# A third order for the list of steps of a two-FFN-plus-attention kernel, with the zero fill moved into the attention part and the idle matmuls taken out

## What was changed

The list is replaced by another order of the same steps. In it `fill` stands among the steps of attention block 1, and the `heat` steps are gone, as is the code for them. Most steps move by some places on some engine; no step is added, and no instruction other than the idle matmuls is removed. After this each line number of the code below line 963 is smaller by 11, and above it by 1.

```diff
-W.0 stats.f1.0 W0.0 bias.A norm.f1.0 stats.f1.1 W0.1 W.1 stats.f1.2 xl.f1.0 stats.f1.3 norm.f1.1 xT.f1.0.C heat.-1.0 heat.-1.1
...
-low.30 low.31 down.29 up.32 xb.33 yt.28 down.30 xb.34 yt.29 fill low.32 gather.f1.1.0 shift.f1.2 yt.30 up.33 down.31 down.32
...
+stats.f1.0 W0.0 W.0 norm.f1.0 stats.f1.1 W0.1 stats.f1.2 norm.f1.1 route_consts xT.f1.0.C W.1 xl.f1.0 W.2 stats.f1.3 gate.f1.0.D
...
+kt.1.2 ksum.1 fill top1.f1.3 Qf.1.0 Qf.1.1 Qf.1.2 kt.1.3 Qf.1.3 oT.0 den.1.0 xl.att.2 comb.f1.3 K.2.0 K.2.1 fstat.f1.3 den.1.1
...
-                elif kind == "heat":
-
-                    n, _ = a
-                    if n >= 0:
-                        pe.wait_ge(kxT_ready, n + 1)
-                        for _ in range(4):
-                            nc.tensor.matmul(psB[:, 1, :], W[:, 0, 0, 0, 0:P], W[:, 0, 1, 0, :], start=True, stop=True)
-                    else:
-                        for _ in range(6):
-                            nc.tensor.matmul(psB[:, 1, 0:P], ident[:, :], ident[:, :], start=True, stop=True)
```

More of the change, by code:

```diff
@@ L70 @@
[L70 to L77, removed]
@@ L83 @@
[L83 to L90, removed]
@@ L91 @@
[L91 to L111, removed]
@@ L112 @@
-finish.f2.2 fstat.f2.3 finish.f2.3 down.69 accT.f2.C
+stats.f1.0 W0.0 W.0 norm.f1.0 stats.f1.1 W0.1 stats.f1.2 norm.f1.1 route_consts xT.f1.0.C W.1 xl.f1.0 W.2 stats.f1.3 gate.f1.0.D
+bias.A norm.f1.2 up.0 xl.f1.1 logits.f1.0 xT.f1.1.C up.1 gate.f1.1.D top.f1.0.0 xl.f1.2 top.f1.0.1 norm.f1.3 Wl.1 top.f1.0.2
+Wl.2 xT.f1.2.C low.0 top.f1.0.3 up.2 logits.f1.1 xl.f1.3 W.3 gate.f1.2.D xT.f1.3.C up.3 gate.f1.3.D soft.f1.0 logits.f1.2 low.1
+low.2 W.4 logits.f1.3 probsT.f1.D top.f1.1.0 down.0 top.f1.1.1 top.f1.1.2 pb.f1 top.f1.1.3 exp.f1.0 up.4 fill1 exp.f1.1 consts
@@ new lines @@
+scatter.f1.0 down.1 Wl.3 scatter.f1.1 low.3 W.5 wv route.f1.1.D up.5 up.6 scatter.f1.2 mix.1 table.f1 scatter.f1.3 scatter.f1.4
+low.4 Wl.4 scatter.f1.5 down.2 scatter.f1.6 scatter.f1.7 mix.3 down.3 slots.f1.1 scatter.f1.8 scatter.f1.9 low.5 Wl.5 wvT.0.C
+up.7 up.8 down.4 wo W.6 down.5 scatter.f1.10 down.6 up.9 up.10 down.7 down.8 low.6 mix.5 low.7 wvT.1.C low.8 Wl.6 mix.7 low.9
+up.11 scatter.f1.11 VW.0.C down.9 picks W.7 low.10 low.11 mix.9 down.10 VW.1.C up.12 down.11 prep VW.2.C W.8 Wl.7 up.13 up.14
@@ new lines @@
+low.12 W.9 VW.3.C down.12 down.13 mix.11 up.15 Wl.8 low.13 bvwo.0.C mix.13 Wl.9 low.14 low.15 down.14 xb.16 bvwo.1.C down.15
+shift.f1.0 xb.17 up.16 mix.15 xb.18 fstat.f1.0 low.16 accT.f1.C up.17 xb.19 up.18 down.16 xb.20 low.17 low.18 kbias up.19 xb.21
+yt.16 low.19 down.17 finish.f1.0 up.20 xb.22 up.21 low.20 down.18 yt.17 stats.att.0 down.19 xb.23 up.22 yt.18 low.21 xb.24
+low.22 yt.19 up.23 gather.f1.1.0 down.20 down.21 norm.att.0 xb.25 yt.20 up.24 soft.f1.1 low.23 down.22 xT.att.0.C xl.att.0 yt.21
@@ new lines @@
+kv.0.3 top1.f1.1 gather.f1.2.1 gs.0 finish.f1.1 den.0.0 stats.att.1 denz.0 kvout.0 den.0.1 G.0 z.0.0 z.0.1 norm.att.1 xT.att.1.A
+z.0.2 gather.f1.2.2 out.0.0 z.0.3 K.1.0 gather.f1.2.3 shift.f1.3 qz.0.0 gather.f1.3.0 qz.0.1 K.1.1 xl.att.1 out.0.1 out.0.2
+top1.f1.2 K.1.2 gather.f1.3.1 K.1.3 qz.0.2 kv.1.0 kv.1.1 outc.0 out.0.3 qz.0.3 Kf.1.0 Q.1.0 Q.1.1 comb.f1.2 Q.1.2 Kf.1.1 kt.1.1
+fstat.f1.2 kv.1.2 Kf.1.2 finish.f1.2 gather.f1.3.2 stats.att.2 gather.f1.3.3 norm.att.2 Q.1.3 kv.1.3 Kf.1.3 xT.att.2.A kvout.1
```

36 lines of the change are left out of this document (29 added, 7 removed).

## What the kernel has to compute

```python
x = x + 0.5 * ffn(layernorm(x))        # f1
x = x + attn(layernorm(x))             # att
x = x + 0.5 * ffn(layernorm(x))        # f2

# ffn: 8 experts of 128 -> 512 -> 128, the two best per token
logits = (x @ gate_w + gate_b) / 0.9;  keep the top 2;  softmax over them
h = gelu(einsum('bsd,edf->bsef', x, w1) + b1)
out = einsum('bse,bsed->bsd', gate_probs, einsum('bsef,efd->bsed', h, w2) + b2)
out = layernorm(out) * ln_g + ln_b

# attn: linear attention, 16 heads of 64, for each block of 512 tokens
qm, km = elu(q) + 1, elu(k) + 1
kv = einsum('nshd,nshm->nhmd', km, v)
z  = 1 / (einsum('nlhd,nhd->nlh', qm, km.sum(1)) + 1e-6)
y  = einsum('nlhd,nhmd,nlh->nlhm', qm, kv, z)
out = einsum('nlhm,hmf->nlf', y, wo) + bo
```

## Where the time went without the edit

| | us |
|---|---|
| median of 3 runs (lowest, highest) | 521.59 (517.3, 523.05) |
| profiled execution, its own time | 521.3 |
| its span, first to last instruction | 519.6 |
| busy in the span: PE, DVE, ACT, POOL | 428.5, 364.4, 276.8, 172.3 |
| mean granted TensorE clock | 0.929 |

### Its profile

The page is one execution under the profiler, slowest core; times in us unless marked ns, Lnnn a source line. Parts: engine busy times, 40 slices in busy tenths (PEclk is TensorE's granted clock), DMA queues, the critical chain, the costliest instruction groups (busy, mean ns, idle before and its releaser), DMA issues.

```text
span 519.6 us, 8106 instructions
## 1 busy us (share of the span) xinstructions
PE 428.5 (82%) x2599; PEld 338.0 (65%) x2599; DVE 364.4 (70%) x790; ACT 276.8 (53%) x560; POOL 172.3 (33%) x253
## 2 busy tenths in 40 slices
...
GB/s 186 72 219 239 173 107 120 209 234 163 285 223 296 381 48 36 9 22 17 26 1 1 2 42 0 0 37 42 170 224 236 221 233 170 76 89 97 79 20 40
DMA packets 50815, 62.92 MB, mean 121 GB/s; under 512 B 7771, under 2 KB 36820, under 8 KB 50774
## 3 DMA queue, kind: packets, MB, share of 16 engines
...
## 4 chain that ended last, share of the span: by engine, by line
PE 30%; issue 24%; DVE 15%; POOL 14%; DMA 6%; ACT 6%; SPq 2%; ACTq 0%; POOLq 0%; DVEq 0%
POOL sorted L1587 6%; POOL g L1602 4%; PE psA L703 4%; PE psA L705 4%; PE psA L704 4%; PE psB L703 3%; PE psB L704 3%; PE psB L705 3%; DMA results<-yb 2%; PE psC L963 2%; DVE bst L1189 2%; DMA sorted<-wvT 2%; DVE hh L1361 2%; PE psC L780 1%; PE psB L914 1%
## 5 line engine op out<-in xcount | busy, mean ns | idle before, releaser
L1364 DVE TENSOR_TENSOR hl<-hid,hh 128x1024 fp32r<-128x1024 f32 x70 | 86.0, 1233 | 11.7 <-ACT hh L1096 5.6
L1089 ACT ACTIVATE hid<-psA,cols 128x512 f32<-128x512 f32 (+1 forms) x128 | 66.0, 581 | 23.4 <-DVE hl L1364 14.0
L1587 POOL DMA_INDIRECT sorted<-tok,di x48 | 54.5, 1136 | 52.5 <-DVE di L1339 38.8
L703 PE MATMUL psB<-hh,W 128*128 128x512 f32 (+1 forms) x128 | 47.3, 370 | 10.4 <-DVE hl L1364 9.9
L1567 POOL TENSOR_SCALAR ve<-mv 128x4 f32<-128x4 f32 x20 | 7.5, 377 | 130.1 <-DVE mv L1192 129.8
L1602 POOL DMA_INDIRECT g<-results,di x24 | 24.4, 1018 | 79.0 <-DMA results<-yb 71.8
L1602 POOL DMA_INDIRECT g<-results,dy x24 | 30.5, 1270 | 53.4 <-DMA results<-yb 46.7
L704 PE MATMUL psB<-hl,W 128*128 128x512 f32 (+1 forms) x128 | 45.2, 353 | 0.0
L705 PE MATMUL psB<-hh,W 128*128 128x512 f32 (+1 forms) x128 | 44.9, 351 | 0.0
L1089 ACT ACTIVATE hid<-psA,cols_d 128x256 f32<-128x256 f32 x88 | 34.6, 479 | 15.5 <-PE psA L705 13.4
L703 PE MATMUL psB<-hh,Wd 128*128 128x256 f32 x88 | 26.7, 303 | 17.9 <-issue 15.1
(11 more groups left out here) (257 smaller groups left out, 1233.8 us busy)
## 6 DMA issues: line engine op xcount, KB each, us to landing
...
sorted<-tok SPq DMA_DIRECT2D x1, 7552.0 KB, 22.4
...
sorted<-wvT ACTq DMA_DIRECT2D x1, 2432.0 KB, 8.4
...
```

The lines of the kernel that those rows point to most:

```text
L703: nc.tensor.matmul(o, ah, bh, start=start, stop=False)
L1089: last = nc.scalar.activation(hid[:, u % 2, q * width:(q + 1) * width], ps(st)[:, q * width:(q + 1) * width], ACT.Gelu, bias=bias)
L1364: nc.vector.tensor_tensor(hl[:, u % HS, :], hid[:, u % 2, :], hh[:, u % HS, :].bitcast(F32), ALU.subtract)\
L1587: nc.gpsimd.indirect_dma_start(xs[ix(r)], bass.IndirectOffsetOnAxis(di[:, ix(r), k, j:j + 1], 0), tok[:, j, :], None)\
```

## On the chip

Change in run time: -3.2%.

| | us |
|---|---|
| changed kernel, median of 10 runs (lowest, highest) | 510.52 (500.34, 513.25) |
| kernel before, median of 10 runs beside it | 519.89 (516.29, 523.05) |
| ratio, with its 95% interval | 0.9684 [0.9605, 0.9763] |
| profiled execution of the changed kernel: own time, span, clock | 505.88, 504.1, 0.933 |

The kernel is faster, by 2.4 to 4.0%. The two profiled executions differ by 15.5 us of span.

The account below looks back on a forecast made before the run. PE's longest idle piece, behind the fill in f1's routed units, was taken as the main loss, with scatters and gathers bounding elsewhere. -16.1 - 3 - 3 = -22 from 521.3 gave 499.3, said as 500; range 492 to 511.

Parts of the forecast that it names:

- The fill leaves the routed units: Routed units of f1: PE's 14.60 us stall behind the fill goes, plus 1.5 us of clock; -16.1 us, bounds -17 and -13.
- The fill enters block 1: Attention block 1: the fill lands 17 us before norm.f2.0 needs it, so it costs 0, with 1 as bound.
- The rival of the caught gathers: Block 3's last two gather DMAs wait for the fill, holding ACT at top1.f1.3: 11 us more, 511 us; chance 0.10.
- The start: Before f1's routed units: scatters start 1 us earlier, exp.f1.1 leaves them (-2.5), 0.5 back for clock; -3, bounds -6 and +3.
- The idle matmuls: Start, block 0 and block 3: none lies on the path, so removing them gives and costs 0; bound +3 us.
- The end of the attention: Attention's end: scatters of f2 earlier (-2), PE ahead of them (-1); -3 us, bounds -6 and +3.
- The rest: Other moves in routed units and tail only change who is first among close steps: 0, with 2 us either way.
- Only the stall goes: Whole kernel: order outside the fill is no better, gains and losses cancel, 505 us; chance 0.20.
- The clock: Start and z of block 3: without idle matmuls PE falls to half clock, 2 to 3 us each, 506 to 508; chance 0.10.

Follow-up runs that it names:

- E1: Kernel before with only the fill moved, behind kt.1.2 in block 1; idle matmuls kept: 505.03 us, ratio 0.9740 to before.
- E12: E6 with the fill moved from block 1 into block 0, some 28 us earlier: 503.10 us, ratio 0.9713 to before.
- E4: Changed kernel with the fill put back behind yt.29 in the routed units of f1, no idle matmuls: 520.99 us, ratio 1.0009 to before.
- E7: E1 without the six steps of idle matmuls: 506.99 us, ratio 0.9742 to before.
- E5: E1 with the order of the changed kernel from low.47 to the end (the tail): 507.18 us, ratio 0.9756 to before.
- E11: E6 with steps of block 1 reordered, such as kt.1.3 ahead of the fill and kv.1.3 later: 501.23 us, ratio 0.9663 to before.
- E6: Changed kernel with fill1 issued behind bias.A, and table and slots of f1 ahead of mix.1: 499.75 us, ratio 0.9598 to before.
- E9: E6 with the six steps of idle matmuls put back: 501.20 us, ratio 0.9669 to before.

## Afterwards

### Why the prediction was right, and where it was wrong

The sign was right and the range of 492 to 511 held 510.52, barely. The likeliest time, 500, was too low: 505.88 in the profiled execution, 510.52 as the median.

*The fill leaves the routed units, -16.1.* Right in its mechanism; by E1 15.6 us between medians, 14.2 between own times of the profiled executions. Both lie within the bounds of -17 and -13.

*The fill enters block 1, 0.* Right. No wait at `norm.f2.0` or `top1.f1.3`; the cover was 13 us, not 17. The rival of the caught gathers is refuted: here they would have had to wait 13 us, in E12 11.

*The start, -3.* The first routed unit came 2.5 us earlier, by the -2.5 of `exp.f1.1`. Two pieces of the step failed. "I let the scatters start 1 us earlier": they didn't, because moving `fill1` behind `up.4` cleared the way for the gate rows and made `fill1` itself the last to land; I had counted what it freed and not who waits for it. "PE's 5.03 us at 48.42 should shrink": it became 5.70, a wait for `wv`, which now shares the DMA engines with `fill1`, as W.5 does. And the gain didn't last: the stretch behind it took 4.5 us longer, 2.8 of them by the half clock behind the wait of 3.81 us and 1.7 by `down.15`, which only moved from one side of the event to the other. "PE's end must follow, which the smaller idle piece lets it" missed that: with `down.15` out of it, the wait grew. Nor is the gain there each time: in E4, which has the same start, `fill1` took 14.0 us and the first routed unit came at 89.18.

*The idle matmuls, 0, bound +3.* Within its bound, but "none of them lies on the path" did not hold at the start of E7, where the clock is low until past 24 us and the first routed unit is 2.5 us later. In the changed list no loss shows in the ratio.

*The end of the attention, -3.* This step failed; it measured 0: 188.3 us against 188.1 in E1. PE's wait of 3.08 us went, and others came, PE and POOL:
```profile
330.34 0.63 PE L731 MATMUL psA<-ident,tok 128*128 128x128 f32 x4 [1.25 <-ACT tok L1025]
333.66 1.03 PE L738 MATMUL psA<-gw,xg 128*128 128x8 f32 x8 [0.98 <-ACT xg L1046]
337.79 0.18 PE L750 MATMUL psA<-M,before 128*128 128x32 bf16 x1 [2.09 <-issue]
342.46 1.08 POOL L1576 DMA_INDIRECT sorted<-tok,di  x1 [1.44 <-DVE di L1328]
```
The last eight scatter DMAs start 174.8 us after K.0.0, in E1 174.7 (340.40 less 165.66). POOL spent its wait on `exp.f2.1`, as said, but slots came no earlier.

*The rest, 0 with 2 either way.* Too narrow: +1.8 and -5.6 us behind the attention, where I had said 68 us from the first gather and 62.1 were measured. The tail does hang on the gathers, as said; that POOL takes 36 us for them in one execution and 43 in another, with the norms between, was not in the sum. E5, with the changed tail and 66.2 us, shows that the order alone doesn't give the gain.

*The rivals.* "Only the stall goes", 505, describes E1 and the profiled execution best. "The clock" had the right mechanism in another place: not at z of block 3, but behind the wait for sorted rows. By the Trainium skill (TensorE: Matmul & The Clock Gate, Part 1: The HAM clock gate) the clock falls after idling and returns after sustained work; the rows at 86 agree, while in block 1 it fell without an idle piece over 0.8 us just ahead (E11).

That the range held is partly luck. Of the -22 us some 14 to 16 came, those of the fill. Of the -6 for the start and the end of the attention nothing stayed: up to K.0.0 the changed kernel is 2.0 us later, and from there on as fast as E1. The -5.6 of the tail, which the sum had at 0, made up for that in the profiled execution.

Open stay the 13 us between executions of the changed kernel, and the 6 us between tails of one order, of which POOL's chain of gathers makes up 4 (35.8 us in E6, 40.2 in E9).
